# Order of ScalarE's copies of x and values, and the low part of half of the weight units on VectorE

**Profile.** How to read it: one execution, slowest core, us unless ns; L and a number is a source line. 1 busy time by engine, 2 the same in 40 slices (tenths; PEclk the granted TensorE clock), 3 DMA queues, 4 the chain that set the end, 5 groups by cost and what they waited for, 6 DMA issues and landing times.

```text
span 391.6 us, 11321 instructions; the slowest of 8 cores (387.1 to 391.6 us)
## 1 busy us (share of the span) xinstructions
PE 318.2 (81%) x4648; PEld 279.4 (71%) x4648; DVE 286.4 (73%) x506; ACT 223.7 (57%) x375; POOL 285.8 (73%) x252
## 2 busy tenths in 40 slices
PE   0156578785785999998899888889999999999675
PEld 0144366564664888887778777778887999989675
DVE  2345245481949799999888888898999988879761
ACT  1446356574254787777776676776768754335300
POOL 4888888888896577777666666777668995956920
PEclk9996579699599899999999999999999999999888
DMA  1524334332221122593212111111121644426000
GB/s 32 95 47 101 76 59 89 81 80 62 42 67 28 55 69 72 147 320 124 61 32 55 55 56 57 55 44 48 50 76 51 174 116 157 129 89 209 6 2 0
DMA packets 35187, 31.01 MB, mean 79 GB/s; under 512 B 15808, under 2 KB 28224, under 8 KB 34880
## 3 DMA queue, kind: packets, MB, share of 16 engines
q1 hardware_dynamic: 33088, 28.19, 25.2%
q0 software_dynamic: 2048, 2.10, 3.6%
HBM read 21.89 MB, written 8.39 MB: 77 GB/s over the span
## 4 chain that ended last, share of the span: by engine, by line
PE 42%; POOL 25%; DVE 14%; issue 12%; ACT 6%; DMA 1%; SPq 0%; DVEq 0%; ACTq 0%; POOLq 0%
POOL emb L291 16%; PE bank L898 9%; POOL raw L290 7%; PE bank L908 4%; PE bank L840 4%; PE bank L768 3%; DVE y L584 3%; PE bank L769 3%; PE bank L770 3%; PE bank L884 2%; PE bank L743 2%; POOL rstd L328 2%; PE bank L726 2%; PE bank L807 2%; PE bank L786 2%
## 5 line engine op out<-in xcount | busy, mean ns | idle before, releaser
L305 POOL TENSOR_SCALAR kh<-kt,hmask 128x512 f32<-128x512 f32 x76 | 60.0, 806 | 50.7 <-ACT kt L424 50.7
L291 POOL DMA_INDIRECT emb<-in_tables,xi x64 | 63.3, 989 | 18.9 <-issue 15.0
L898 PE MATMUL bank<-vbd,pt 128*32 128x68 f32 x1536 | 57.1, 305 | 1.1 <-issue 1.0
L898 PEld LDWEIGHTS bank<-vbd,pt 128*32 128x32 f32 x1536 | 48.2, 123 | 7.2 <-issue 7.1
L328 POOL TENSOR_TENSOR rstd<-var,mhalf 128x8 f32<-128x8 f32 x24 | 39.6, 1650 | 18.9 <-DVE var L657 16.9
L297 POOL TENSOR_TENSOR ul<-raw,uh 128x1024 fp32r<-128x1024 f32 x20 | 51.6, 2607 | 0.0
L371 ACT ACTIVATE pr<-s 128x512 f32<-128x512 f32 x48 | 28.7, 633 | 21.7 <-DVE s L546 21.1
L682 DVE TENSOR_TENSOR xn<-cen,rstd 128x512 f32<-128x512 f32 x24 | 25.9, 1080 | 16.1 <-POOL rstd L328 16.1
L768 PE MATMUL bank<-eth,uh 128*128 128x256 f32 x128 | 37.3, 292 | 0.5 <-DVE h L565 0.5
L769 PE MATMUL bank<-etl,uh 128*128 128x256 f32 x128 | 36.2, 283 | 0.0
L770 PE MATMUL bank<-eth,ul 128*128 128x256 f32 x128 | 36.2, 282 | 0.0
(11 more groups left out here) (93 smaller groups left out, 895.5 us busy)
## 6 DMA issues: line engine op xcount, KB each, us to landing
raw<-in_W SPq DMA_DIRECT2D x20, 512.0 KB, 3.9
v_scratch<-v SPq DMA_DIRECT2D x24, 256.0 KB
vbd<-v_scratch SPq DMA_DIRECT2D x96, 64.0 KB
emb_rows<-emb SPq DMA_DIRECT2D x16, 128.0 KB
emb<-emb_rows SPq DMA_DIRECT2D x1, 2048.0 KB, 11.6
emb<-in_tables,xi POOLq DMA_INDIRECT x64
w<-in_Wall SPq DMA_DIRECT2D x2, 240.0 KB
bo_b<-in_bo SPq DMA_DIRECT2D x2, 96.0 KB
```

The source lines that it names most:

```text
L291: pool.indirect_dma_start(emb[:, c, :], None, table, bass.IndirectOffsetOnAxis(xi[:, c:c + 1], 0)).then_inc(gathered[t], 16)
L305: last = pool.tensor_scalar(kh[m % 2][:, :, h, :], kt[:].rearrange("p (a f) -> p a f", f=F), hmask[:, h:h + 1], 1.0, ALU.mult, ALU.mult)
L898: last = pe.matmul(bank[6 + a // 2][F * p4:F * p4 + F, c:c + VC], pt[n % 2][:, g, F * pair:F * pair + F], vbd[n % 3][:, p4, :, PQ * g + a] ...
```

**Old kernel.**

| what | us |
|---|---|
| time before, median of 3 runs | 394.24 (393.86 to 397.15) |
| the profiled execution | 393.35 |
| its span on the slowest core | 391.6 |
| TensorE busy | 318.2 (81%) |
| VectorE busy | 286.4 (73%) |
| ScalarE busy | 223.7 (57%) |
| GpSimd busy | 285.8 (73%) |
| low part of a unit (`ul`, line 297), 20 times on GpSimd | 51.6, 2.61 each |
| TensorE busy from 317 to 334 us | 17.00 of 17.00, granted clock 1.00 |
| TensorE busy from 350 to 366 us | 13.91 of 16.00, granted clock 1.00 |
| TensorE busy from 366 to 380 us | 10.13 of 14.00, granted clock 0.83 |
| TensorE busy from 380 to 391.6 us | 7.63 of 11.60, granted clock 0.79 |

**Computes.**

```python
emb = tables[jnp.arange(F), Xi] * Xv
att = emb
for l in range(L):
    o = mha(att, Wqkv[l], bqkv[l], Wo[l], bo[l])
    o = o + jax.nn.relu(att @ Wr.T + br)
    o = jax.nn.relu(o)
    att = layer_norm(o, gamma, beta)
att_logit = att.reshape(B, -1) @ Wf + bf
h = jax.nn.relu(emb.reshape(B, -1) @ W1 + b1)      # 2048 -> 1024
h = jax.nn.relu(h @ W2 + b2)                       # 1024 -> 512
dnn_logit = h @ Wd + bd
return att_logit + dnn_logit
```

**Modification.** In a stage where a tile comes back while values are copied (stages 7 to 23), ScalarE now copies `xh` and `x` first and the values after them. In stages 5 and 6 that order was there already. Of the 20 low parts, ten (5, 7, 9, 11, 13, 15 and 16 to 19) are now made by VectorE at the end of its stage, one stage ahead of their use; the other ten stay on GpSimd. The load of a buffer and TensorE wait for whichever engine made the part.

```diff
+def lowered_by_dve(u):
+    return u >= 16 or (u >= UB and u % 2 == 1)
+
+def lowered_count(u):
+    return sum(1 for v in range(u + 1) if lowered_by_dve(v) == lowered_by_dve(u))
...
+    def lowered(u):
+        return S["ul_dve_ready" if lowered_by_dve(u) else "ul_ready"], lowered_count(u)
...
                 if u >= UB:
-                    sp.wait_ge(S["ul_ready"], u - UB + 1)
+                    sp.wait_ge(*lowered(u - UB))
                 sp.dma_start(raw[:, u % UB, :, :], W12[u]).then_inc(raw_loaded[u % UB], 16)
...
                 for u in units_at(m + 1):
-                    lower_unit(u)
+                    if not lowered_by_dve(u):
+                        lower_unit(u)
...
+                for c in returned_at(m):
+                    copy_x(c)
                 if live(m) and not input_last(m):
                     copy_values(m)
-                for c in returned_at(m):
-                    copy_x(c)
                 if input_last(m):
                     copy_values(m)
...
+            def lower_unit(u):
+
+                dve.wait_ge(S["uh_ready"], u + 1)
+                dve.tensor_tensor(ul[:, u % UB, :, :], raw[:, u % UB, :, :], uh[:, u % UB, :, :], ALU.subtract
+                                  ).then_inc(S["ul_dve_ready"], 1)
...
                     if u >= U1:
                         second_hidden(u - U1)
+                    if u + UB < UNITS and lowered_by_dve(u + UB):
+                        lower_unit(u + UB)
...
-                pe.wait_ge(S["ul_ready"], u + 1)
+                pe.wait_ge(*lowered(u))
```

More of the change, by code:

```diff
@@ L170, in build @@
         emb_scaled emb_stored rows_loaded et_turned eth_ready etl_ready
-        uh_ready ul_ready unit_done chunk_done h1_ready h1h_ready h1l_ready h2_ready
+        uh_ready ul_ready ul_dve_ready unit_done chunk_done h1_ready h1h_ready h1l_ready h2_ready
         vbd_zeroed vbd_ready wh_ready wl_ready xh_ready xl_in_ready xl_ready x_ready xt_done
```

**After the run.** Faster: a run takes 0.76% less time than it did.

The changed kernel takes 391.06 us (median of 20 runs) where the kernel before takes 393.81 us in the same comparison; the ratio is 0.9924, with a 95% interval of 0.9901 to 0.9946. That is 3.0 us less, worked out from the ratio (2.1 to 3.9 us by its interval); some executions of either kernel are in a slower state of the chip, which the ratio leaves out and the medians do not. The profiled execution took 391.63 us, with a span of 389.8 us on its slowest core.

What follows compares the result with a forecast made beforehand. The prediction took VectorE and TensorE to set the attention stages' period in turns, with TensorE nearly full up to 350 us. It summed 3.6 - 2 - 5 = -3.4 us to 390.8 us, range 386.0 to 395.0 us.

Steps and rivals of the forecast that it cites:

- VectorE stalls for the values in six attention stages without a fill: Attention stages without a transposed-embedding fill: VectorE's residual sum starts some 0.6 us later in each of six, +3.6 us.
- Eight fill stages: Attention stages with a transposed-embedding fill: TensorE's wait for x goes, later values eat most of VectorE's 0.84 us; -2 us.
- The moved units: Last two stages: VectorE saves 4 to 6 us net of the ten units added at about 1.3 us, -5 us.
- The three earlier stages with units: Weight-unit stages up to 350 us: TensorE is nearly full, so nothing is gained.
- TensorE's granted clock: Behind 350 us: TensorE idles some 10 us and its granted clock falls to 0.8; no time of its own.
- The strongest way to the other side: VectorE's units wait for GpSimd, about 2.9 us each, fill stages gain nothing: about 400 us; slower by over 1% 0.10.

**Why the prediction was right.**

The main cause of the outcome: at the end of the kernel VectorE sets the pace, and there its operations were waiting behind GpSimd's subtractions. The kernel before, in its last stages (start, duration, engine, line, operation, tiles):

```profile
357.41 1.92 DVE L584 TENSOR_SCALAR y<-y 128x512 f32<-128x512 f32 x1
...
364.58 10.18 POOL L297 TENSOR_TENSOR ul<-raw,uh 128x1024 fp32r<-128x1024 f32 x4
364.65 2.82 DVE L682 TENSOR_TENSOR xn<-cen,rstd 128x512 f32<-128x512 f32 x1 [1.75 <-POOL rstd L328]
...
368.34 1.65 DVE L568 TENSOR_TENSOR h1l<-h,h1h 128x256 fp32r<-128x256 f32 x1 [0.48 <-ACT h1h L393]
...
372.43 2.87 DVE L555 TENSOR_TENSOR xw<-xf,cols 128x512 f32<-128x512 f32 x1
```

Moving units 16 to 19 to VectorE took those four subtractions away from GpSimd. With only these four moved, the kernel took 390.53 us against 394.02 us (ratio 0.9912, 0.9888 to 0.9936); with them cut to 8 of 1024 columns on GpSimd and nothing added to VectorE, 387.11 us (ratio 0.9838), and `xn` (the normalized tile), `h1l` (the low part of a first-layer output of the other network) and `xw` (the product for the logit) fell from 2.82, 1.65 and 2.87 us to 0.69, 0.43 and 0.68 us. All moved units without the other half of the change gave 388.51 us (ratio 0.9877, 0.9819 to 0.9935). TensorE's waits in the trace before hold none for a low part, so it was not an earlier low part that helped. The swapped order of ScalarE's copies gives part of it back: alone it took 395.45 us (ratio 1.0026, 1.0003 to 1.0050).

The prediction was 390.8 us, the sum of +3.6, -2 and -5 us from 394.24 us; 391.06 us was measured. Point by point, with stretches taken between starts of VectorE operations on the slowest core of each profile:

- **VectorE stalls for the values in six attention stages without a fill, +0.6 us each, +3.6 us.** Right. The period went from 9.3 to 9.93 us, and VectorE's residual sum waits 0.52 us for the values, which now end after x. Over the six stages that is +3.7 us, in the changed kernel as with the swap alone. VectorE's one other wait of note there, 0.70 us for ScalarE's square of VectorE's own result, kept its length, so a delay of its input became a delay of the stage. The size was partly luck: the rows that the prediction read give 0.47 us (ScalarE's copies end at 156.16, the residual sum started at 155.69), and it wrote 0.6 us. From start to start, the residual sum now follows the operation ahead of it after 1.61 instead of 1.00 us: the 0.52 us of waiting, and 0.09 us by which the two no longer overlap.
- **Eight fill stages, -0.25 us each, -2 us.** Right in mechanism, a little small. Seven of the eight went from 10.97 to 10.59 us and the first one lost 0.08 us, together -2.7 us. TensorE's 1.42 us wait for x shrank to 0.36 us, but the values came later and VectorE waits 0.54 us for them. VectorE's wait of 0.84 us for TensorE's output product vanished, and 0.84 less 0.54 is 0.30 of the 0.38 us gained; the rest is VectorE's centring of the tile (`cen`), which took 0.89 us instead of 0.98 in such a stage, for a reason that no run shows. The whole swap is therefore +1 us where +1.6 us was counted.
- **The moved units, -5 us, as VectorE's net saving of 4 to 6 us in the last two stages.** Right in mechanism, too large. Behind VectorE's last output sum (`y<-bank,r`) five VectorE operations got shorter: the relu of y by 1.49 us, `xn` by 2.13, two `h1l` by 1.22 each and one `xw` by 2.19 us, 8.25 us together. The four units take 4.55 us, counted from their starts to the next operation. The difference is 3.70 us, and the stretch from that sum to the first of VectorE's four outputs of the second hidden layer (`h<-bank`) fell from 20.76 to 17.06 us. The three earlier stages with units, predicted to be even, came to +1.0, -0.4 and -0.4 us.
- **TensorE's granted clock.** The prediction had it only as a sign that TensorE idles at the end, and put no time on it. On four of eight cores of the kernel before, the slowest among them, the four second-layer outputs took 9.0 us from first to last instead of 7.5 us, because of a stretch at a lower clock (a mean of 0.70 from 377.5 to 383.2 us on the slowest core). With all moved units alone they took 7.5 us on all eight cores, in the changed kernel on seven and 8.25 us on one. On the slowest cores the moved units thus come to +0.3, -3.7 and -1.5 us, 4.9 us less. That this is near the 5 us predicted is luck, since 1.5 us of it came by a way that was not counted.
- **The sum.** Added up on the slowest cores of the two profiles, the whole change is -3.9 us, or -2.4 us without the clock; the 3.0 us measured (2.1 to 3.9) lies between, and 3.4 us was predicted. The swap was counted 0.6 us too dear and VectorE's saving about 1.6 us too large, and these errors partly cancel. The range, 386.0 to 395.0 us, held the time of the kernel before too, so that the time fell into it proves little; the waits and durations above carry the account.
- **The strongest way to the other side, units on VectorE that themselves wait for GpSimd and take 2.9 us.** It did not happen. The ten subtractions on VectorE took 1.22 us each, against 2.63 us of one on GpSimd. For the last four GpSimd has nothing to do; the other six fell wholly or for the most part into gaps of GpSimd, as the next fence shows for one.

The timeline of both engines in stage 26 of the changed kernel:

```profile
350.23 2.39 POOL L310 TENSOR_TENSOR ul<-raw,uh 128x1024 fp32r<-128x1024 f32 x1
350.30 2.86 DVE L702 TENSOR_TENSOR xn<-cen,rstd 128x512 f32<-128x512 f32 x1 [1.75 <-POOL rstd L341]
...
354.39 1.22 DVE L587 TENSOR_TENSOR ul<-raw,uh 128x1024 fp32r<-128x1024 f32 x1
...
355.04 2.83 POOL L310 TENSOR_TENSOR ul<-raw,uh 128x1024 fp32r<-128x1024 f32 x1 [2.42 <-ACT uh L401]
...
356.48 1.67 DVE L582 TENSOR_TENSOR h1l<-h,h1h 128x256 fp32r<-128x256 f32 x1 [0.48 <-ACT h1h L407]
```

`xn` starts 0.07 us after GpSimd's subtraction and ends at 353.16, 0.54 us after its end at 352.62: it waits and then runs. GpSimd stands idle for 2.42 us until ScalarE has the next high part, and VectorE's unit fits there. The next subtraction of GpSimd starts while VectorE's unit is still running and takes 2.83 instead of 2.39 us, which fits that here it is GpSimd that waits. Two operations of VectorE still wait in such a stage, which is why the six odd units bring little.

**What to carry to other kernels.**

Read the duration of an operation in the stretch where it sits, not as a mean: `xn` at 0.68 us in one stage and 2.88 us in another is a wait hidden in busy time, and no list of idle times shows it. Work moved onto the engine that sets the pace can make that engine faster, if the work was blocking it from elsewhere; the sum to make is what the freed operations lose (8.25 us here) against what the moved ones take there (4.55 us). And where two engines take turns at setting the period, bringing one copy forward puts another one back: look first for the engine that sets the period, and ask which of its inputs comes later.

**What the runs showed of the hardware.**

Not every VectorE operation waits for GpSimd. In the first stage with units of the changed kernel GpSimd subtracts without a break for 10.52 us, and VectorE's timeline beside it shows which ones do:

```profile
304.20 10.52 POOL L310 TENSOR_TENSOR ul<-raw,uh 128x1024 fp32r<-128x1024 f32 x4
...
307.63 0.35 DVE L618 RECIPROCAL rden<-bank 128x16 f32<-128x16 f32 x2
307.90 1.76 DVE L604 TENSOR_SCALAR y<-y 128x512 f32<-128x512 f32 x1
309.58 0.41 DVE L627 TENSOR_TENSOR on<-bank,rden 128x256 f32<-128x256 f32 x1
309.92 0.67 DVE L608 TENSOR_REDUCE ysum<-y 128x8 f32<-128x512 f32 x1
...
310.84 1.62 DVE L612 SCALAR_TENSOR_TENSOR cen<-ysum,y 128x512 f32<-128x512 f32 x1
312.38 2.89 DVE L569 TENSOR_TENSOR xw<-xf,cols 128x512 f32<-128x512 f32 x1
```

The reciprocal and the product `on`, which read a PSUM bank, and the reduction `ysum`, with one input in SBUF, take what they take elsewhere (0.35, 0.41 and 0.67 us). The relu of y from SBUF to SBUF takes 1.76 us instead of 0.36, and `cen` and `xw`, with two inputs in SBUF, 1.62 and 2.89 us instead of 0.68 each; the shorter times are those of the next stage, in which GpSimd is idle beside them. The Trainium skill, in "SBUF — State Buffer", section "Who interferes with whom", says that a VectorE instruction with two SBUF inputs, or in a mode that uses both of its ports, and a GpSimd instruction that reads SBUF share a port pair, that whoever comes second waits for the other's whole instruction, and that reductions do not take part. The trace agrees for all six of these operations; that the relu can run in such a mode is the page's account, and no run here shows it apart from its 1.76 us.

The granted clock at the very end differed between kernels and between cores. Windows of the kernel before with only ScalarE's order swapped, over the last three second-layer units (stretch, its length, busy time of TensorE, its weight loads, VectorE, ScalarE and GpSimd with counts, TensorE's granted clock as a share of 2.4 GHz, DMA share, GB/s):

```profile
370.00:378.00 8.00, 6.74 (x46) 6.33 (x44) 7.34 (x7) 2.03 (x3) 5.38 (x3) 0.85 0.00 0
378.00:383.80 5.80, 5.09 (x31) 5.12 (x31) 0.95 (x3) 0.00 (x0) 0.00 (x0) 0.71 0.01 3
383.80:387.20 3.40, 3.40 (x31) 3.40 (x30) 0.56 (x2) 0.00 (x0) 0.00 (x0) 1.00 0.00 0
```

And the same of the changed kernel:

```profile
369.00:376.20 7.20, 6.91 (x49) 6.67 (x48) 6.54 (x9) 2.43 (x4) 0.00 (x0) 0.85 0.00 0
376.20:380.50 4.30, 3.77 (x33) 3.64 (x31) 0.95 (x4) 0.00 (x0) 0.00 (x0) 1.00 0.02 4
380.50:383.90 3.40, 3.40 (x31) 3.40 (x30) 0.56 (x2) 0.00 (x0) 0.00 (x0) 1.00 0.00 0
```

The second window of each, which runs from the first second-layer outputs to the third, takes 5.8 us at a mean of 0.71 (part of it at 1.2 GHz, half of full speed) and 4.3 us at 1.00. TensorE was busy for 84% of the window ahead of it in the first case and for 96% in the second, at a mean clock of 0.85 in both; why the clock fell again in one and not in the other is not shown. The four outputs took about 9.0 us from first to last on five of eight cores with the swap alone and on four of eight before, and 7.5 us on the others. With all moved units alone, and with units 16 to 19 cut on GpSimd, they took 7.5 us on all eight; in the changed kernel one core took 8.25 us, and with only units 16 to 19 moved two took 8.2 and 8.4 us. How much of the measured 3.0 us is the clock was not separated.
